# Order of the queues around the layer boundary in a two-layer graph network, and the next pair's h in the first step

## The edit

In GpSimd's queue bv is added tile by tile, as each tile of x1 is done, with the scale and shift of layer 1 between them. In SyncE's queue the next x load stands before the store of the first g. In ScalarE's queue high_z(0) stands before next_h(0) and (1), high_z(1) before next_h(2) and (3), and exp(0) before high_gT(0). In the first step the key bias and the statistics of pair 1 come before the low parts of kp, next_h(0..3) stands between the copies of kp, the turns follow, the last weight pieces and the high part of the sums come earlier, the sums stand before av, and VectorE makes half of the low parts of hT.

```diff
--- before.py
+++ after.py
@@ -237,13 +237,12 @@
 
             def step(i, layer0=True, layer1=True, more=True):
                 j = i - 1
-                if layer0 and layer1:
-                    store_blocks(1, 0, g_turned, T * j + NT, g_stored)
-                    load_turned(1, 0, g_stored, j + 1, g_moved)
                 if layer1 and more:
                     sp.wait_ge(xb_done, T * (i + 1))
                     load_x(i + 1)
                 if layer0 and layer1:
+                    store_blocks(1, 0, g_turned, T * j + NT, g_stored)
+                    load_turned(1, 0, g_stored, j + 1, g_moved)
                     store_blocks(1, 1, g_turned, T * (j + 1), g_stored)
                     load_turned(1, 1, g_stored, j + 1, g_moved)
                 if not layer1:
@@ -280,9 +279,9 @@
             pool.wait_ge(ident_done, 1)
             pool.tensor_scalar(diagonal[:, :], ident[:, :], -1.0, None, ALU.mult).then_inc(diagonal_done, 1)
 
-            def scale_and_shift(n, i):
-
-                for g in range(G):
+            def scale_and_shift(n, i, graphs=range(G)):
+
+                for g in graphs:
                     tiles = slice(NT * g, NT * g + NT)
                     pool.wait_ge(moments_done[n], 2 * (G * i + g + 1))
                     pool.tensor_tensor(rs[n][:, 0, tiles], var_eps[n][:, tiles], minus_half[:, :],
@@ -294,10 +293,10 @@
                     pool.tensor_tensor(rs[n][:, 1, tiles], mean_sum[n][:, tiles], half_rstd[n][:, tiles],
                                        ALU.mult).then_inc(shift_done[n], 1)
 
-            def add_bv(i):
-                pool.wait_ge(x_loaded, 16 * (i + 1))
-                for t in range(T):
-                    pool.tensor_tensor(xb[:, t, :], x_in[:, t, :], bv_b[:, :], ALU.add).then_inc(xb_done, 1)
+            def add_bv(i, t):
+                if t == 0:
+                    pool.wait_ge(x_loaded, 16 * (i + 1))
+                pool.tensor_tensor(xb[:, t, :], x_in[:, t, :], bv_b[:, :], ALU.add).then_inc(xb_done, 1)
 
             def low_tile(dst, high, t, high_done, count, done):
 
@@ -322,11 +321,15 @@
                 if not layer0:
                     return
                 if layer1:
-                    scale_and_shift(1, j)
-                    pool.wait_ge(x1_done, T * i)
-                add_bv(i)
-                if not layer1:
-                    scale_and_shift(0, i + 1)
+                    for t in range(T):
+                        pool.wait_ge(x1_done, T * j + t + 1)
+                        add_bv(i, t)
+                        if t > 0:
+                            scale_and_shift(1, j, range(t - 1, min(t, G)))
+                else:
+                    for t in range(T):
+                        add_bv(0, t)
+                    scale_and_shift(0, 1)
                 if layer1:
                     low_gT(j, 0)
                     low_gT(j, 1)
@@ -341,7 +344,7 @@
                 pool.tensor_tensor(sum_l[:, :, :], w[:, :, 0, :], sum_h[:, :, :].bitcast(F32),
                                    ALU.subtract).then_inc(sum_split, 1)
                 if more:
-                    for t in range(T):
+                    for t in range(T if layer1 else NT):
                         low_hT(i + 1, t)
                 else:
                     scale_and_shift(1, i)
@@ -534,12 +537,10 @@
                         if t == 1:
                             sums()
                 if layer0:
-                    if layer1 and not more:
+                    if not (layer1 and more):
                         sums()
                     for t in range(T):
                         av(t)
-                        if not layer1 and t == 1:
-                            sums()
                 if not more:
                     layer1_products(0)
                     layer1_products(1)
@@ -636,12 +637,39 @@
                     act.wait_ge(w_done, G * i + g + 1)
                     nc.scalar.activation(w_h[:, g], w[:, g], ACT.Copy).then_inc(w_high, 1)
 
+                def high_sum():
+
+                    act.wait_ge(w_summed, G * (i + 1))
+                    nc.scalar.activation(sum_h[:, :, :], w[:, :, 0, :], ACT.Copy).then_inc(sum_high, 1)
+
                 def next_h(t):
-                    if t == 0 and layer1:
-                        act.wait_ge(g_turned, T * (j + 1))
+                    if t == 0:
+                        act.wait_ge(*((g_turned, T * (j + 1)) if layer1 else (key_bias_done, T)))
                     relu_norm(0, x_in, i + 1, t)
 
-                if layer0:
+                if not layer1:
+                    for dt in range(DT - 1):
+                        high_kp(dt)
+                    next_h(0)
+                    next_h(1)
+                    high_kp(DT - 1)
+                    next_h(2)
+                    next_h(3)
+                    high_weight(2)
+                    high_v(0)
+                    act.wait_ge(weight_split, 3)
+                    exp(0)
+                    exp(1)
+                    high_w(0)
+                    high_w(1)
+                    high_v(1)
+                    high_weight(3)
+                    high_sum()
+                    high_v(2)
+                    high_v(3)
+                    for t in range(T):
+                        high_hT(1, t)
+                elif layer0:
                     high_kp(0)
                     if layer1:
                         act.wait_ge(key_bias_done, T * (i + 1))
@@ -653,14 +681,11 @@
                         relu_norm(1, x1, j, 3)
                     high_kp(2)
                     high_kp(3)
-                    if not layer1:
-                        high_weight(2)
-                        act.wait_ge(weight_split, 3)
                     high_v(0)
+                    exp(0)
                     if layer1:
                         high_gT(0)
                         high_gT(1)
-                    exp(0)
                     exp(1)
                     high_w(0)
                     if layer1:
@@ -669,33 +694,26 @@
                     high_w(1)
                     for t in range(1, T):
                         high_v(t)
-                if more:
-                    next_h(0)
-                    next_h(1)
                 if layer1:
                     high_z(0)
-                if more:
-                    next_h(2)
-                    next_h(3)
-                if layer1:
+                    if more:
+                        next_h(0)
+                        next_h(1)
                     high_z(1)
+                    if more:
+                        next_h(2)
+                        next_h(3)
                     high_z(2)
-                if layer0:
-                    act.wait_ge(w_summed, G * (i + 1))
-                    nc.scalar.activation(sum_h[:, :, :], w[:, :, 0, :], ACT.Copy).then_inc(sum_high, 1)
-                if layer1:
+                    if layer0:
+                        high_sum()
                     high_z(3)
-                else:
-                    high_weight(3)
-                if more:
+                if layer1 and more:
                     for g in range(G):
-                        if layer1:
-                            copy_ha(g)
+                        copy_ha(g)
                         high_hT(i + 1, NT * g)
                         high_hT(i + 1, NT * g + 1)
-                    if layer1:
-                        copy_ha(2)
-                        copy_ha(3)
+                    copy_ha(2)
+                    copy_ha(3)
                 elif layer0 and not more:
                     copy_ha(0)
                     for t in range(T):
@@ -836,6 +854,12 @@
                 def low_last(dt):
                     low(hT_l[:, dt, :], bank[TR_BANK + dt % 2][:, :], hT_h[:, dt, :], last_high, dt + 1, last_split)
 
+                def low_hT(i, t):
+
+                    dve.wait_ge(hT_high, T * (i - 1) + t + 1)
+                    nc.vector.tensor_tensor(by_blocks(hT_l, t), turned_tile(t), by_blocks(hT_h, t).bitcast(F32),
+                                            ALU.subtract).then_inc(hT_split, 1)
+
                 def weigh(g):
 
                     if g == 0:
@@ -892,65 +916,68 @@
                     nc.vector.reciprocal(sum_inv[:, :], sums[:, :]).then_inc(sum_inv_done, 1)
                     dve.wait_ge(sum_inv_done, i + 1)
 
-                if layer0:
+                if not layer1:
+                    for t in range(T):
+                        key_bias_of(0, t, ahead=False)
+                    for g in range(G):
+                        layer0_stats(1, g)
+                    for dt in range(DT):
+                        low_kp(dt)
+                    dve.wait_ge(weight_split, 2)
+                    turn_h(1, 0)
+                    low_weight(2)
+                    low_v(0)
+                    turn_h(1, 1)
+                    for g in range(G):
+                        weigh(g)
+                    for g in range(G):
+                        split_w(dve, 0, g)
```

(64 more changed lines are left out.)

## What the kernel has to compute

```python
h = relu(layernorm(x))                       # layer 0: attention masked and weighted by adj
query, keyt, value = h @ Wq.T + bq, h @ Wk.T + bk, h @ Wv.T + bv
weight = adj * exp(query @ keyt.T)
x = x + (weight / weight.sum(axis=2, keepdims=True)) @ value
h = relu(layernorm(x))                       # layer 1: mean over neighbours (the kernel calls this h "g")
agg = (adj @ h) / maximum(adj.sum(-1, keepdims=True), 1e-6)
x = x + relu(concat([h, agg], axis=2) @ W.T)
```

## The kernel as it stood

| | before |
|---|---|
| median of 3 runs | 2059.47 us |
| profiled execution, its time / span | 2038.23 us / 2036.4 us |
| TensorE busy | 1983.7 us, 97% of the span |
| VectorE / ScalarE / GpSimd busy | 64% / 38% / 44% |
| granted TensorE clock, mean | 0.992 |
| load of x for a pair, 1,024 KB, issue to landing | 6.0 us (median of 32) |
| store of one graph's blocks, 512 KB | 2.7 us |
| load of a quarter of the turned tiles, 128 KB | 2.8 us |

### Profiler output for the unedited kernel

The page is one execution under the profiler, slowest core; times in us unless marked ns, Lnnn a source line. Parts: engine busy times, 40 slices in busy tenths (PEclk is TensorE's granted clock), DMA queues, the critical chain, the costliest instruction groups (busy, mean ns, idle before and its releaser), DMA issues.

```text
span 2036.4 us, 28198 instructions
## 1 busy us (share of the span) xinstructions
PE 1983.7 (97%) x9356; PEld 1655.3 (81%) x9356; DVE 1309.0 (64%) x2329; ACT 778.2 (38%) x1289; POOL 889.0 (44%) x958
## 2 busy tenths in 40 slices
PE   8799999999999999999999999999999999999999
PEld 6688888888888888888888888888888878878887
DVE  5665666666667666666666666656676656666654
ACT  3333433333433434443334333334334343333432
POOL 2354444444444444444445444444444444344530
PEclk9899999999999999999999999999999999999999
DMA  4324333333434244334343333344342333424321
GB/s 160 114 99 129 129 104 128 112 114 129 126 106 134 99 128 129 113 108 137 100 134 124 113 113 124 102 132 127 98 136 99 127 118 103 129 93 134 124 73 42
DMA packets 162369, 236.47 MB, mean 116 GB/s; under 512 B 14768, under 2 KB 111024, under 8 KB 162352
## 3 DMA queue, kind: packets, MB, share of 16 engines
q1 hardware_dynamic: 162352, 236.25, 35.8%
HBM read 137.63 MB, written 98.57 MB: 116 GB/s over the span
## 4 chain that ended last, share of the span: by engine, by line
PE 41%; DVE 22%; issue 13%; DMA 9%; POOL 7%; ACT 5%; SPq 2%; DVEq 0%; POOLq 0%; ACTq 0%
PE bank L361 14%; PE bank L363 13%; PE bank L362 13%; DMA turned<-turned_store 4%; DVE h L786 4%; DMA turned_store<-blocks 4%; DVE x L871 4%; DVE stats L750 3%; POOL gT_l L305 3%; DVE w L844 3%; SPq L212 2%; POOL w_l L187 2%; DVE deg L774 2%; DVE blocks L730 2%; DVE y L856 1%
## 5 line engine op out<-in xcount | busy, mean ns | idle before, releaser
L305 POOL TENSOR_TENSOR gT_l<-turned,gT_h 128x512 fp32r<-128x512 f32 x124 | 157.4, 1291 | 302.4 <-ACT gT_h L608 302.4
L305 POOL TENSOR_TENSOR hT_l<-turned,hT_h 128x512 fp32r<-128x512 f32 x124 | 183.0, 1497 | 186.9 <-ACT hT_h L577 186.9
L856 DVE SCALAR_TENSOR_TENSOR y<-bank,deg_inv,y 128x512 f32<-128x512 f32 x128 | 96.1, 750 | 217.0 <-PE bank L363 215.5
L361 PE MATMUL bank<-wb_h,gT_h 128*128 128x512 f32 x496 | 197.4, 398 | 29.5 <-DVE kz_l L726 29.5
L361 PE MATMUL bank<-hT_h,n_h 128*128 128x512 f32 x512 | 201.2, 393 | 10.0 <-POOL hT_l L305 10.0
L617 ACT ACTIVATE y<-bank 128x512 f32<-128x512 f32 x128 | 76.6, 598 | 335.4 <-PE bank L363 335.4
L726 DVE TENSOR_TENSOR kz_l<-bank,kz_h 128x512 fp32r<-128x512 f32 x128 | 88.5, 691 | 176.5 <-ACT kz_h L562 176.5
L362 PE MATMUL bank<-hT_l,n_h 128*128 128x512 f32 x512 | 200.9, 392 | 0.0
L363 PE MATMUL bank<-hT_h,n_l 128*128 128x512 f32 x512 | 200.7, 392 | 0.0
L602 ACT ACTIVATE kz_h<-bank,kp_bias 128x512 fp32r<-128x512 f32 x128 | 87.7, 685 | 295.2 <-PE bank L363 291.2
L361 PE MATMUL bank<-wv_h,hT_h 128*128 128x512 f32 x512 | 199.6, 390 | 0.0
(11 more groups left out here) (125 smaller groups left out, 4777.8 us busy)
## 6 DMA issues: line engine op xcount, KB each, us to landing
turned_store<-blocks SPq DMA_DIRECT2D x124, 512.0 KB, 2.7
turned<-turned_store SPq DMA_DIRECT2D x496, 128.0 KB, 2.8
x_in<-x SPq DMA_DIRECT2D x32, 1024.0 KB, 6.0
out<-x SPq DMA_DIRECT2D x124, 256.0 KB, 2.0
adjT<-adj_t SPq DMA_DIRECT2D x32, 512.0 KB, 3.5
w<-adj SPq DMA_DIRECT2D x32, 512.0 KB, 4.6
x<-wq SPq DMA_DIRECT2D x4, 256.0 KB, 4.0
xb<-wk SPq DMA_DIRECT2D x4, 256.0 KB, 4.4
```

The source lines that it names most:

```text
L305: pool.tensor_tensor(by_blocks(dst, t), turned_tile(t), by_blocks(high, t).bitcast(F32), ALU.subtract).then_inc(done, 1)
L361: pe.matmul(dst, lh, rh, start=first, stop=False)
L856: nc.vector.scalar_tensor_tensor(out=y[:, :], in0=bank[L1_BANK + 1][:, :], scalar=deg_inv[:, t:t + 1], in1=y[:, :], op0=ALU.mult, op1=ALU. ...
```

## Measured

New time over old: 0.9646, so faster.

The changed kernel takes 1982.4 us (median of 4 runs, 1980.8 to 1983.5), the kernel before 2058.7 us in the same comparison: a ratio of 0.9646, with a 95% interval of 0.9588 to 0.9704. The profiled executions are 57.4 us apart (1980.83 against 2038.23 us), less than the medians, because the kernel before has no one time: in the 26 further runs beside the experiments it took from 2034.6 to 2070.2 us, with medians of 2044.2 and 2048.3 us.

A forecast was written before the change was run, and what follows sets the result against it. TensorE, busy 97% of the span, was taken as the bound, with only gaps removable. From 2038.2 us, less 29.5 (loop waits), 3 (restarts) and 16.5 (head), came 1989; with a little left for what stays, 1993 us, range 1978 to 2018.

The forecast's parts named there:

- the head: First step: waits of 2.7 us for the sums and 9.99 us for the next pair's h go, with slow restart: 16.5 us.
- what stays: Whole kernel: a little left for gaps that remain, raising the sum from 1989 to 1993 us.
- What bounds it: Whole kernel: TensorE, busy 97% of the span; no matmul removed, so only its gaps and the slow pace after them can go.
- The order of z removes the loop's wait: Loop: high_z ahead of h frees z's split from x's load and GpSimd; all 29.5 us of kz_l waits go.
- bias by tile and x's load ahead of g's first store: Loop, GpSimd and SyncE queues: they start x's load earlier, which gives nothing by itself.
- the loop's term: Loop: 29.5 us for 29 waits on kz_l, plus 3 us for the restarts behind them.
- restarts: Loop: TensorE's slow resumption after each wait on kz_l, about 0.1 us each, 3 us in all.
- The way to the slower side: Loop: x's load (6.0 us) delays turned g; half reaching TensorE in 30 steps gives 2080 us; slower by over 1%: 0.03.
- The spread of before: Kernel before: two of three timed runs were 1% longer, taken to come from longer gaps.

## Review

### Why the prediction was right, and where it was not

The forecast was 1993 us (1978 to 2018), reached from 2038.2 us by taking away the loop's waits and those of the first step (the head) and leaving 4 us for what stays; the kernel took 1982.4 us, against 2058.7 before.

- **What bounds it: right.** No matmul was to go, only gaps of TensorE. In the profile after, a loop step takes 60.68 us within hundredths, and TensorE is 98% of the chain that ended last.
- **The order of z removes the loop's wait: right as to the mechanism.** Before, z(2) waited in 29 steps, 29.5 us in all, for the split of z(0), whose copy stood behind two h pieces on ScalarE; these waited for a scale on GpSimd, which stood behind the second half of g. With z's copies put ahead of h and nothing else, 2.6 us of these waits stayed and the kernel took 2002.2 us. That the split of z then no longer hangs on a load or on GpSimd holds in most steps only: in three, g's second half came so late (28.7 to 28.9 us into the step) that z's copy, behind it on ScalarE, was late too.
- **That bias by tile and x's load ahead of g's first store give nothing by themselves: wrong.** This step failed. With those two and exp(0) first, and z left behind h, the kernel took 1996.1 us against 2044.2, and the wait was gone as well. What I had not followed is the queue of DMAs: x's load no longer lies right before the second store of g, which goes out 1.8 us later but lands in 3.4 us and not 6.8, so g, the scale and h come about 1.6 us earlier, enough for a wait that was 0.3 to 1 us in most steps. In the changed kernel the loop's gain is covered twice: with z's copies put back behind h it takes 1984.3 us.
- **The size of the loop's term: too small, 32.5 us forecast and 41.6 us measured** (44.0 us in steps 1 to 30 less the 2.4 us of slow matmuls in step 1 that belong to the head). The waits were 29.5. Each also hides 0.16 us, since a matmul is shown with 0.39 us while the next starts after 0.23: 4.7 us over 29 waits. Two waits of over 3 us brought the granted clock down, at 2.9 and 1.7 us more. The other 27 restarts took 0.1 us each, as forecast. The 4 us left for what stays were wrong too: none of these waits stayed.
- **The head: 16.5 us forecast, 14.4 measured** (12.0 us off step 0 and 2.4 off the slow matmuls at the start of step 1); 1.1 us of a new wait for the low parts of h and 0.5 us for the sums stay. Between two kernels with g early and z behind h, the first step's new order gave 11.8 us, though it brought a wait of 1.9 us into step 1. On the old loop, alone, it was not told apart from nothing (ratio 0.9962, 0.9921 to 1.0003); there step 1 got a wait of 3.5 us. That z's order hides such a wait the forecast did not have.
- **The way to the slower side was real.** The forecast said that x's load ahead of g's store could turn the result, at 2080 us. With x's load moved and nothing else, the kernel took 2145.4 us: the load went out 11.9 us into the step, the first half of g came 6 us later, exp behind it on ScalarE too, and TensorE waited 86.1 us for exp. In the change the bias by tile lets the load go at 8.6 us, and exp(0) stands ahead of g's copy; which of the two saves it was not tried.
- **The spread of before was read right as a matter of longer waits, though only as a guess.** The kernel before ran from 2034.6 to 2070.2 us. All kernels whose loop lost the wait kept within 3 us, but for the order of z alone, with 6.2. The profile shows the source in small: in the two steps of 66.9 and 65.9 us the second half of g was copied 29.0 and 29.2 us into the step, in the others at 26.1 to 27.8, and there too each tenth later is a tenth more of the step (26.1 us: 61.2; 26.5: 61.6; 27.5: 62.7). In these two steps the second store of g, behind x's load, took 9.4 and 9.5 us to land, in place of 6.8. What slows it in some steps was not found.

The main cause of the gain is the end of the loop's wait of z(2) for z(0)'s copy: 41.6 of the 57.4 us between the profiles. It had two sufficient remedies in the change, z's copy ahead of h (2002.2 us alone) and x's load out from between the two stores of g, with the bias by tile and exp(0) first (1996.1 us, z's copy left behind h). The first step's new order gives some 12 to 14 us more.

How a stall and its restart are read, in the step of 66.9 us before (TensorE's timeline; then busy times of the engines and the granted clock, the last figure but two, in three stretches around it). The wait is 3.23 us; behind it a matmul follows the last by 0.43 us, not 0.23, for some 6 us:

```profile
1660.99 0.76 PE L361 MATMUL bank<-wb_h,gT_h 128*128 128x512 f32 x1 [3.23 <-DVE kz_l L726]
1661.55 0.63 PE L362 MATMUL bank<-wb_l,gT_h 128*128 128x512 f32 x1
1661.98 0.63 PE L363 MATMUL bank<-wb_h,gT_l 128*128 128x512 f32 x1
```

```profile
1650.00:1657.00 7.00, 7.00 (x33) 5.79 (x32) 3.38 (x9) 3.13 (x6) 2.67 (x3) 1.00 0.28 75
1661.50:1666.50 5.00, 5.00 (x13) 3.88 (x12) 1.23 (x2) 0.53 (x3) 0.00 (x0) 0.50 0.37 138
1667.00:1672.00 5.00, 5.00 (x23) 4.11 (x22) 3.26 (x6) 1.20 (x3) 1.30 (x1) 1.00 0.43 151
```

The granted clock is 1.00 (2.4 GHz) before the wait, 0.50 (1.2 GHz) behind it, and 1.00 again. TensorE counts as fully busy in all three, so only the clock and the number of matmuls (33 in 7 us, 13 in 5, 23 in 5) show the loss.

The Trainium skill, "Perfetto Trace Analysis", section "Tensor Engine Instruction (MATMUL, LD_WEIGHTS)", says that TensorE's end times are estimated by the profiler. The trace agrees: matmuls are shown to end 0.39 us after their start, though the next begins after 0.23, and so a wait is shown 0.16 us shorter than the time lost.

### What to carry to other kernels

Before two remedies for one wait are added up, follow the late piece back through every queue, DMA included: here a 1,024 KB load issued between the two halves of a store-and-load chain delayed the half that was needed last (its store took 6.8 us, not 3.4), and the orders that moved it out were worth as much as reordering the engine that waits. See first that the load can be issued when its turn comes; moved alone it stood in the queue unissued, held up the store behind it, and cost 97 us here. And price a loop by the time from one step to the next against the step without a wait, not by the idle time listed.

### What the runs showed of the hardware that was not expected

- In the profile of before, the loop's 27 waits of 0.3 to 2.0 us cost little beyond themselves (about 0.1 us at restart), while two of 3.23 and 3.37 us were followed by matmuls at 0.43 us each, 2.9 and 1.7 us in all. The length of the wait does not settle it, though. With the bias by tile and nothing else, waits of 1.81, 1.84, 1.89 and 1.98 us were each followed by 1.6 to 1.7 us of slow matmuls (granted clock 0.50), and one of 2.14 us by none. The wait of 2.65 us for the sums in step 0 was followed by 1.5 us of them in the kernel before, and by none in that kernel.
- Small losses in this kernel do not add: alone against the kernel before, x's load moved is +97 us and the bias by tile +22, by medians; the two together with exp(0) first are -48.
